# Users ranked from the longest list down, and the next group's first sort in front of the second chunk's product

## The chip, the cores and the metric

The kernel runs on one core of one Trainium2 chip. A time is the device time of one execution in microseconds; a timed result is the median of several executions. The engines are PE (matrix products), ACT (activations and copies), DVE (elementwise work, reductions, maxima), POOL (issues the indirect gathers) and SP (issues plain transfers and counts landings).

## The reference

A recommender scores 2048 users. Each user has 200 history entries, an id of a user table (25,000 rows), an id of an item table (62,500 rows) and some dense and categorical values. An id past a table's end reads that table's last row. The computation:

```python
hist = hist_W[history_seq]                       # (2048, 200, 64), table of 62,501 rows
t = i_emb[:, None, :]
feat = concat([hist, t, hist * t, hist - t])     # (2048, 200, 256)
h = relu(feat @ aW0 + ab0); h = relu(h @ aW1 + ab1)
scores = where(history_seq == 0, -1e9, (h @ aW2 + ab2)[..., 0])
pooled = einsum('bl,bld->bd', softmax(scores), hist)
x = concat([u_emb, i_emb, c_emb, d_emb, user_dense, item_dense, pooled])
y = sigmoid(relu(relu(x @ mW0 + mb0) @ mW1 + mb1) @ mW2 + mb2)
```

Item ids in the history run up to 500,000, so most entries are past the end and read the same last row. Only the others, some 48 of 200 for a user, name rows of their own.

## The kernel before, in words

Entries that read the last row are scored once per user and counted (`n_last`); only the other rows, the *list* of a user, are gathered. User row and item row are two more entries of the list unless they, too, are the last row of their table. All three tables stand in one table in device memory: user rows, item rows, history rows, and behind them 128 rows of padding spaced by 16.

Users are worked on in 16 groups of 128, one user to a partition. Partition p holds 16 users. Group 0 takes, of the partition's first two users, the one with the shorter history list. The other 1920 are ranked over the whole chip by the length of their lists (`level`, `same`, `above`, `rank0`, `tie_n`, `rank`) and cut into 15 groups, so that a group's lists are about equally long. A group is as long as its longest list (`reach`, `max_col`), in chunks of eight slots, at least six (`MIN_CHUNKS`); `plan` holds each group's chunks and first chunk, `slots_of` how many slots of a chunk are gathered. Ranks run from the shortest list up. Rank g*128 to g*128+127 is group g+1: `pick_group` (L1185) builds a 0/1 selection, PE multiplies users' histories by it (`permute`, L725 to L729), and ACT copies the result to `moved` and `side_all` (L631, L632, `moved_ready`).

**One chunk's way.** DVE turns a user's row numbers into *keys*, the negated row number, and with MAX8 (L954) takes the eight largest, writes the row numbers (L956) and the keys (L958), and overwrites the eight taken keys (L959, MATCH_REPLACE8) with a far negative value: that is `sort_step`. Keys below the padding's own key become the padding row of the partition. SP sends the row numbers of a chunk from `rows_all` to one of six index buffers (`refill`, L425), three chunks ahead of the chunk that has just landed. POOL issues one indirect gather per slot (L460): 128 rows of 64 floats into `hist_in`, six buffers. When a chunk has landed, SP says so (`landed`), and ACT copies it for PE (L540, `hist_pe`) and for DVE (L546, `rows_x`). PE transposes it, ACT evicts the transpose (L610, `hT`), DVE multiplies it by the item (`times_item`, L1065, `pT`), PE adds up the first layer (L713, L718, L793), ACT applies ReLU (L585, h1), PE and ACT the second layer (L803, L603), PE the scores (L825). DVE masks them and takes the running maximum (`softmax`, L1197 to L1204), ACT the exponential (L578), and DVE adds the weighted rows to the running sum (`sum_before`, L1074, L1079; `go_on` adds L1209).

**Order on DVE, written out by hand.** Chunk 0 of a group: masks, `times_item` for the next chunk, `softmax`. Chunk 1: `go_on`, `times_item` for chunk 2, `softmax`, then, when `moved_ready` says that the next group's users are there, `prepare` (L924 to L930, the keys), `count_last` (L940 to L949) and the next group's first two sorts. Chunk 2: `go_on`, the third sort, `times_item`, `softmax`, then the MLP's one-hot tables (L1252), the spread of the finished group's logits (L1261 to L1269) and the next selection (L1185). From chunk 3 on: `go_on`, one sort of the next group as long as it has chunks, `times_item`, `softmax`. Sorts that are still left run at the group's end. The last group has no next one; it fills the padding chunks (L1303) instead. Behind the last chunk come the final sum and the three-layer MLP.

**Setup.** SP loads ids and two users' histories first (`first`), then constants, histories, weights. DVE makes group 0's keys (L908 to L930), takes their eight largest (L967), sends six as slots 2 to 7 of chunk 0 (L968), counts, maps the ids, and writes slots 0 and 1 with user and item row, whether or not they are the last row (L1006). Then follow chunk 1's sort, ranking and plan, chunks 2 and 3, chunk 4 on; `v2` (L1172) splits the histories for the exact product.

Of the kernel before, what the change touches and what calls it, by code (L numbers as in the profile page):

```python
# [8 lines left out]
ALU = mybir.AluOpType  # L9
# [3 lines left out]
P = 128  # L13
# [11 lines left out]
FAR = -float(1 << 20)  # L25
PAD_STEP = 16
# [22 lines left out]
def const_columns(W, G1, NV):  # L49
    at, cols = 0, {}  # L50
    for name, n in (("ident", P), ("iota", P), ("levels", W + 1), ("earlier", G1 * G1), ("vocab", NV + 1),
                    ("lane", 1), ("below", 1), ("top", 1), ("span", 1), ("pad_row", 1),
                    ("pad_key", 1)):
        cols[name] = (at, at + n)
        at += n
# [3 lines left out]
def build(nc, a, out):  # L59
# [14 lines left out]
    LAST_KEY = -float(BASE + LAST)  # L74
# [24 lines left out]
    with ctx:  # L99
# [30 lines left out]
        c_pad_row, c_pad_key = of(cst, ccols, "pad_row"), of(cst, ccols, "pad_key")  # L130
# [89 lines left out]
        item_first = sb("item_first", [P, 1])  # L220
        has_last = sb("has_last", [P, 1])
# [658 lines left out]
        def _(dve):  # L880
# [19 lines left out]
            dve.memset(key[:, L:W], FAR)  # L900
            dve.memset(has[:, :], 1.0)
            dve.memset(has_not[:, :], 0.0)
            dve.memset(item_second[:, :], 1.0)
            dve.memset(item_first[:, :], 0.0)
# [17 lines left out]
            def prepare(g, src, zero, n0):  # L922
# [7 lines left out]
                dve.scalar_tensor_tensor(out=key[:, 0:L], in0=key_row[:, :], scalar=zero - BASE,  # L930
                                         in1=pad_row[:, :], op0=ALU.add, op1=ALU.add).then_inc(prep_step, 1)

            def send_far():

                dve.scalar_tensor_tensor(out=key[:, 0:L], in0=key_row[:, :], scalar=FAR, in1=key[:, 0:L],
                                         op0=ALU.mult, op1=ALU.add).then_inc(prep_step, 1)

            def count_last(g, n0):

                dve.tensor_scalar(key_row[:, :], key[:, 0:L], LAST_KEY, None, ALU.is_le).then_inc(prep_step, 1)  # L940
                dve.tensor_scalar(has[:, :], key[:, L:W], LAST_KEY, None, ALU.is_gt).then_inc(prep_step, 1)
# [9 lines left out]
            def sort_step(k, slots=None):  # L951
# [14 lines left out]
            dve.wait_ge(consts_loaded, 16)  # L966
            chain(dve.max(top8[:, :], key[:, 0:L]))  # L967
            dve.tensor_scalar(idx[0][:, 2:SLOTS], top8[:, 0:SLOTS - 2], c_pad_key, -1.0, ALU.max, ALU.mult  # L968
                              ).then_inc(first_rows, 1)
# [3 lines left out]
            chain(dve.tensor_scalar(top8[:, SLOTS - 2:SLOTS], top8[:, SLOTS - 2:SLOTS], 0.0, -FAR, ALU.mult, ALU.add))  # L973
            dve.tensor_scalar(key_row[:, :], key[:, 0:L], LAST_KEY, None, ALU.is_le).then_inc(prep_step, 1)
            dve.wait_ge(prep_step, 5)
            chain(dve.match_replace(key[:, 0:L], top8[:, :], key[:, 0:L], FAR))
            dve.sem_inc(sort_chain, 3)
            dve.sem_inc(sorting, 1)
# [19 lines left out]
            for k in range(2):  # L998
                dve.tensor_scalar(key_base[:, k, :], row_nat[:, k, :], -1.0, -float(k * NU), ALU.mult, ALU.add)
                ins = dve.tensor_scalar(key_far[:, k, :], row_nat[:, k, :], float(sizes[k] - 1),  # L1000
                                        FAR, ALU.is_equal, ALU.mult)
# [6 lines left out]
            chain(ins)  # L1008
            chain(dve.tensor_tensor(seen2[:, :], seen[:, 0, :], seen[:, 1, :], ALU.add))
# [478 lines left out]
```

## Time and profile before

| | |
|---|---|
| Median of 3 timed runs | 1038.0 us (1035.74 to 1039.56) |
| The profiled execution | 1039.37 us, span 1037.6 us |
| Granted TensorE clock, mean | 0.843 |
| Busy: PE, DVE, ACT, POOL | 756.9, 664.6, 403.8, 765.2 us |
| Gathers (L460) | 802 |
| DMA | 30.34 MB, 29 GB/s on the mean |

Busy time is the sum of an engine's instructions; register, branch, semaphore and DMA-issuing instructions don't count. In a row of the timeline stand start, duration, engine, line, operation, output and inputs, and in brackets the engine's idle time ahead of it with what ended it. "SPq" is a transfer issued from SP, "issue" a time in which the engine waited for nothing that the profile shows.

### The profile page before, as it was taken

To read this page: it belongs to the slowest core of one execution; us is meant where nothing else is said; L and a number is where in the kernel's file an instruction comes from. 1 tells how busy PE (TensorE), PEld (TensorE's weight loads), DVE (VectorE), ACT (ScalarE), POOL (GpSimd) and SP (SyncE) were. 2 spreads that over 40 slices of the span, in tenths; PEclk is the share of its full clock that TensorE was granted. 3 is DMA by queue.
4 is the path that set the end of the run, shared out by engine and by line. 5 is a ranking of instruction groups with operands and counts; after the bars stand their busy time and mean duration, and the time that the engine had idled before them with its cause. 6 is when DMAs were issued, how large, how long until landed. Compare 5 with 4: busy or idle time off the path is not lost.

```text
span 1037.6 us, 16968 instructions
## 1 busy us (share of the span) xinstructions
PE 756.9 (73%) x3410; PEld 416.8 (40%) x3411; DVE 664.6 (64%) x2010; ACT 403.8 (39%) x891; POOL 765.2 (74%) x809
## 2 busy tenths in 40 slices
PE   3667868687777777677868778886777766777676
PEld 1343434344343435243533435343353433434334
DVE  8776576767676766655666666656667466565533
ACT  4433443434343443343334444343344333432423
POOL 6777767777777777777777777777777777777772
PEclk9678898979897988888888978788689886887967
DMA  4111111111111111111111111111111111111110
GB/s 150 28 24 28 26 22 27 27 26 27 27 26 27 26 27 27 27 26 27 27 26 27 27 26 27 27 27 26 27 27 26 27 27 26 27 27 27 26 27 12
DMA packets 42986, 30.34 MB, mean 29 GB/s; under 512 B 29104, under 2 KB 29248, under 8 KB 42976
## 3 DMA queue, kind: packets, MB, share of 16 engines
q0 software_dynamic: 25664, 26.33, 14.5%
q1 hardware_dynamic: 17312, 3.91, 1.8%
q14 instruction: 8, 0.07, 0.0%
q8 instruction: 2, 0.03, 0.0%
HBM read 29.72 MB, written 0.01 MB: 29 GB/s over the span
## 4 chain that ended last, share of the span: by engine, by line
POOL 48%; issue 28%; PE 8%; DVE 6%; POOLq 5%; ACT 2%; DMA 1%; DVEq 1%; ACTq 0%; SPq 0%
POOL hist_in L460 48%; POOLq L484 3%; DMA hist_in<-in_table,idx 1%; PE psL L793 1%; PE psL L713 1%; PE psL L718 1%; PE psT L701 1%; DVE rows_x L1079 1%; DVE prod L1074 1%; ACT h L585 1%; PE psL L803 1%; PE psS L825 1%; DVE wide_f L1176 1%; PE psV L725 0%; PE psV L678 0%
## 5 line engine op out<-in xcount | busy, mean ns | idle before, releaser
L460 POOL DMA_INDIRECT hist_in<-in_table,idx x802 | 763.0, 951 | 258.2 <-issue 243.3
L713 PE MATMUL psL<-itemT,aw 128*128 (+1 forms) x214 | 147.6, 779 | 9.1 <-ACT itemT L551 9.1
L793 PE MATMUL psL<-pT,aw 128*128 128x512 f32 x214 | 134.5, 715 | 11.4 <-DVE pT L1065 11.4
L718 PE MATMUL psL<-hT,aw 128*128 128x512 f32 x214 | 142.7, 754 | 0.0
L1079 DVE TENSOR_REDUCE rows_x<-prod 128x585 f32 (+1 forms) x108 | 129.1, 1196 | 17.7 <-DVE prod L1074 17.7
L1065 DVE TENSOR_TENSOR pT<-psT,itemT 128x512 f32<-128x512 f32 x107 | 74.0, 692 | 93.9 <-ACT hT L610 76.3
L825 PEld LDWEIGHTS psS<-aw,h 128*128 128x128 f32 x428 | 74.3, 226 | 142.6 <-DVE rows_x L1079 76.0
L585 ACT ACTIVATE h<-psL,aw 128x512 f32<-128x512 f32 x107 | 73.6, 688 | 139.5 <-PE psL L793 138.9
L803 PE MATMUL psL<-h,aw 128*64 128x256 f32 x428 | 75.5, 433 | 67.3 <-ACT h L585 67.2
L825 PE MATMUL psS<-aw,h 128*128 128x4 f32 x428 | 67.1, 262 | 71.0 <-DVE rows_x L1079 46.6
L578 ACT ACTIVATE psS<-score,neg_max 128x9 f32<-128x9 f32 x107 | 29.1, 272 | 223.6 <-DVE neg_max L1204 223.6
L1074 DVE TENSOR_TENSOR prod<-rows_x,psS 128x585 f32<-128x585 f32 x108 | 82.6, 765 | 50.0 <-ACT psS L578 36.4
L701 PE MATMUL psT<-cst,hist_pe 128*128 128x128 f32 x428 | 81.3, 320 | 37.5 <-ACT hist_pe L540 35.9
L546 ACT ACTIVATE rows_x<-hist_in (+1 forms) x107 | 66.9, 625 | 63.0 <-DVE rows_x L1079 63.0
L540 ACT ACTIVATE hist_pe<-hist_in 128x512 f32 (+1 forms) x107 | 66.8, 624 | 55.8 <-SPq L445 55.7
L701 PEld LDWEIGHTS psT<-cst,hist_pe 128*128 128x128 f32 x428 | 54.1, 162 | 77.2 <-ACT hist_pe L540 75.4
L803 PEld LDWEIGHTS psL<-h,aw 128*64 128x64 f32 x428 | 22.4, 142 | 141.4 <-ACT h L585 140.9
L1197 DVE SCALAR_TENSOR_TENSOR score<-psS,aw,keep 128x8 f32<-128x8 f32 x107 | 23.7, 222 | 67.3 <-PE psS L825 67.3
L793 PEld LDWEIGHTS psL<-pT,aw 128*128 128x128 f32 x214 | 41.9, 224 | 60.2 <-DVE pT L1065 41.7
L610 ACT ACTIVATE hT<-psT 128x512 f32<-128x512 f32 x91 | 54.4, 598 | 24.5 <-PE psT L701 19.8
L725 PE MATMUL psV<-v,pick 128*128 128x234 bf16 x240 | 56.5, 266 | 5.8 <-DVE pick L1185 5.8
L603 ACT ACTIVATE h<-psL,aw 128x256 f32<-128x256 f32 x107 | 50.4, 471 | 17.2 <-PE psL L803 16.9
(241 smaller groups left out, 1043.9 us busy)
## 6 DMA issues: line engine op xcount, KB each, us to landing
hist_in<-in_table,idx POOLq DMA_INDIRECT x802, 2.5
idx<-rows_all SPq DMA_DIRECT2D x111, 4.0 KB
hist_nat<-in_history SPq DMA_DIRECT2D x2, 500.0 KB, 6.9
mw<-in_mlp SPq DMA_DIRECT2D x1, 658.5 KB, 8.4
aw<-in_attention SPq DMA_DIRECT2D x1, 420.5 KB, 7.9
hist_nat<-in_history SPq DMA_DIRECT2D x1, 400.0 KB, 5.7
cst<-in_consts SPq DMA_DIRECT2D x1, 349.5 KB, 3.3
side_nat<-in_side SPq DMA_DIRECT2D x1, 272.0 KB, 7.4
```

Source lines behind the costliest of these rows:

```text
L460: pool.indirect_dma_start(out=hist_in[:, p, j, :], out_offset=None, in_=a["table"], in_offset=bass.IndirectOffsetOnAxis(ap=idx[p][:, j:j + ...
L546: act.activation(dst, rows_of(at), ACT.Copy).then_inc(copied, 1)
L585: act.activation(h1[:, :], psL1[:, :], ACT.Relu, bias=b0).then_inc(h1_ready, 1)
L701: ins = pe.transpose(psT[:, q * P:(q + 1) * P], hist_pe[:, q * P:(q + 1) * P], ident)
L713: pe.matmul(psL1[:, :].rearrange("p (q n) -> p q n", q=PAIRS), w_item, item, start=True, stop=False)
L718: pe.matmul(psL1[:, :], w_hist, hT[:, :], start=False, stop=False)
L793: pe.matmul(psL1[:, :], w_prod, pT[:, :], start=False, stop=True).then_inc(l1_done, 1)
L803: ins = pe.matmul(psL2[u * 2 * H2:(u + 1) * 2 * H2, 0:2 * P], w1, h1[:, u * 2 * P:(u + 1) * 2 * P], start=True, stop=True)
L825: ins = pe.matmul(dst, h2[:, q * P:(q + 1) * P], w2.rearrange("p (u e) -> p u e", u=2), start=True, stop=True)
L1065: dve.tensor_tensor(pT[:, :].rearrange("p (q n) -> p q n", q=PAIRS), psT[:, :].rearrange("p (q n) -> p q n", q=PAIRS), item, ALU.mult).the ...
L1074: dve.tensor_tensor(prod[:, :, :], rows_x[:, bass.ds(other, 1), :, :].rearrange("p o j f -> p (o j) f"), e9.rearrange("p (j o) -> p j o", ...
L1079: dve.tensor_reduce(rows_x[:, bass.ds(half, 1), SLOTS, :].rearrange("p o f -> p (o f)"), prod[:, :, :].rearrange("p j f -> p f j"), AX.X, ...
```

## The change

The table is reversed and has no padding rows behind it: row r becomes row TOP - r. A key is now the new row number itself, positive for a real row; 0 is the last history row, and an entry that reads the last row is pushed to the negated padding row of its partition (`c_far`, 1 + 1171 p; for user and item `c_side_far`). Taken keys become -1 (`GONE`). The row number is the key's absolute value, written as max(key, -key). So a slot without an entry reads row 1 (from a taken key) or the partition's padding row. Thresholds and masks follow.

Ranks run from the longest list down: `rank` and `limit` change sign, nothing else in the plan does. Group 0 stays the first group.

In setup, slots 0 and 1 come from a second maximum over all keys, user and item among them; the first eight taken by the first maximum are marked as before. User and item rows that are the last one take no slot, which the count of group 0 follows (`has_sum`). Some counting moves behind chunk 1's sort. The wait for the constants moves behind the first maximum.

In the loop, chunk 1's `times_item` and `softmax` move behind the next group's `prepare`, `count_last` and first sort, and its second sort comes last.

```diff
@@ prepare, send_far, count_last
-                dve.scalar_tensor_tensor(out=key[:, 0:L], in0=key_row[:, :], scalar=zero - BASE,
+                dve.scalar_tensor_tensor(out=key[:, 0:L], in0=key_row[:, :], scalar=zero + LAST,
...
-                dve.scalar_tensor_tensor(out=key[:, 0:L], in0=key_row[:, :], scalar=FAR, in1=key[:, 0:L],
+                dve.scalar_tensor_tensor(out=key[:, 0:L], in0=key_row[:, :], scalar=c_far, in1=key[:, 0:L],
...
@@ sort_step
-                dve.tensor_scalar(rows_all[:, flat] if slots is None else slots, top8[:, :], c_pad_key, -1.0,
-                                  ALU.max, ALU.mult).then_inc(sorted_, 1)
+                dve.scalar_tensor_tensor(out=rows_all[:, flat] if slots is None else slots, in0=top8[:, :], scalar=-1.0,
+                                         in1=top8[:, :], op0=ALU.mult, op1=ALU.max).then_inc(sorted_, 1)
...
-                dve.match_replace(key[:, :], top8[:, :], key[:, :], FAR).then_inc(sort_chain, 1)
+                dve.match_replace(key[:, :], top8[:, :], key[:, :], GONE).then_inc(sort_chain, 1)
@@ setup
-            dve.wait_ge(consts_loaded, 16)
             chain(dve.max(top8[:, :], key[:, 0:L]))
...
+            dve.wait_ge(consts_loaded, 16)
             send_far()
-            chain(dve.tensor_reduce(n_last[:, 0:1], key_row[:, :], AX.X, ALU.add))
-            dve.tensor_scalar(level[:, 0:1], n_last[:, 0:1], -2.0, 2.0 * L + 4.0 - W, ALU.mult, ALU.add)
...
-            own_keys = key_base[:, :, 0:1].rearrange("p k o -> p (k o)")
-            dve.tensor_scalar(idx[0][:, 0:2], own_keys, -1.0, None, ALU.mult).then_inc(sorted_, 1)
-            dve.tensor_scalar(vals_all[:, 0:2], own_keys, 1.0, None, ALU.mult)
             chain(ins)
+            chain(dve.tensor_tensor(key[:, L:W], key_base[:, :, 0:1].rearrange("p k o -> p (k o)"),
+                                    key_far[:, :, 0:1].rearrange("p k o -> p (k o)"), ALU.add))
+            dve.tensor_scalar(has[:, :], key[:, L:W], 0.0, None, ALU.is_gt)
+            dve.wait_ge(prep_step, 6)
+            chain(dve.max(top8[:, :], key[:, :]))
+            dve.scalar_tensor_tensor(out=idx[0][:, 0:2], in0=top8[:, 0:2], scalar=-1.0, in1=top8[:, 0:2],
+                                     op0=ALU.mult, op1=ALU.max).then_inc(sorted_, 1)
+            dve.tensor_scalar(vals_all[:, 0:2], top8[:, 0:2], 1.0, None, ALU.mult)
+            chain(dve.tensor_scalar(top8[:, 2:SLOTS], top8[:, 2:SLOTS], 0.0, TAKEN, ALU.mult, ALU.add))
+            chain(dve.match_replace(key[:, :], top8[:, :], key[:, :], GONE))
...
             sort_step(1, idx[1][:, :])
+            chain(dve.tensor_reduce(n_last[:, 0:1], key_row[:, :], AX.X, ALU.add))
+            dve.tensor_scalar(has_not[:, :], has[:, :], -1.0, 1.0, ALU.mult, ALU.add)
+            dve.tensor_tensor(has_sum[:, :], has[:, 0:1], has[:, 1:2], ALU.add)
+            chain(dve.tensor_tensor(item_second[:, :], has[:, 0:1], has[:, 1:2], ALU.mult))
+            chain(dve.tensor_tensor(has_sum[:, :], has_sum[:, :], n_last[:, 0:1], ALU.subtract))
+            dve.tensor_scalar(level[:, 0:1], has_sum[:, :], 2.0, 2.0 * L - W, ALU.mult, ALU.add)
+            chain(dve.tensor_tensor(item_first[:, :], has[:, 1:2], item_second[:, :], ALU.subtract))
@@ rank
-            chain(dve.tensor_scalar(rank[:, :], rank_down[:, :], -1.0, G1 * P / 2.0 - 1.0, ALU.mult, ALU.add))
+            chain(dve.tensor_scalar(rank[:, :], rank_down[:, :], G1 * P / 2.0, None, ALU.add))
@@ the loop over groups, chunk 1
                 go_on(t, odd, even)
-                times_item(g, t + 1)
-                softmax(t, 1)
                 dve.wait_ge(moved_ready, g + 2)
...
                     sort_step(next_before + 0)
-                    sort_step(next_before + 1)
...
+                times_item(g, t + 1)
+                softmax(t, 1)
+                with dve.If(g < G - 1):
+                    sort_step(next_before + 1)
@@ lay_out
-        [w["user_W"], w["item_W"], w["hist_W"], np.zeros((P * PAD_STEP, D), f)], axis=0)}
+        [w["user_W"], w["item_W"], w["hist_W"]], axis=0)[::-1].copy()}
...
-    limit = G1 * P / 2 - P * (np.arange(G) * 1.0)
+    limit = P * (np.arange(G) - 1.0) - G1 * P / 2
```

## Rows read from the trace of the kernel before

**Rows 1.** The page, part 4: chain of waits, shares by engine

```profile
POOL 48%; issue 28%; PE 8%; DVE 6%; POOLq 5%; ACT 2%; DMA 1%; DVEq 1%; ACTq 0%; SPq 0%
```

**Rows 2.** Stretches: length, busy us (and instructions) per engine, TensorE clock, DMA share

```profile
7.75:1010.14 1002.39, 739.85 (x3345) 406.32 (x3347) 649.12 (x1955) 392.28 (x867) 755.47 (x794) 0.85 0.16 28
1010.14:1037.60 27.46, 17.08 (x67) 10.47 (x63) 10.05 (x23) 9.91 (x21) 7.56 (x8) 0.72 0.08 12
```

**Rows 3.** POOL's waits: releaser, us in total, times, longest

```profile
POOL hist_in L460 <- issue: 243.3, 790, 1.4
POOL hist_in L460 <- DMA idx<-rows_all: 7.1, 2, 5.3
```

**Rows 4.** Timeline of POOL (start, duration)

```profile
50.67 2.88 POOL L460 DMA_INDIRECT hist_in<-in_table,idx  x1 [0.30 <-issue]
...
80.35 0.95 POOL L460 DMA_INDIRECT hist_in<-in_table,idx  x1 [0.30 <-issue]
...
137.93 0.95 POOL L460 DMA_INDIRECT hist_in<-in_table,idx  x1 [5.25 <-DMA idx<-rows_all]
```

**Rows 5.** Timeline of ACT: copies of landed chunks, and one h1

```profile
68.54 0.62 ACT L540 ACTIVATE hist_pe<-hist_in 128x512 f32 x1
...
161.55 0.62 ACT L540 ACTIVATE hist_pe<-hist_in 128x512 f32 x1
...
215.78 0.62 ACT L540 ACTIVATE hist_pe<-hist_in 128x512 f32 x1
...
981.86 0.63 ACT L540 ACTIVATE hist_pe<-hist_in 128x512 f32 x1
...
989.28 0.69 ACT L585 ACTIVATE h<-psL,aw 128x512 f32<-128x512 f32 x1 [1.19 <-PE psL L793]
...
1011.71 0.63 ACT L540 ACTIVATE hist_pe<-hist_in 128x512 f32 x1 [1.84 <-SPq L445]
...
1018.15 0.62 ACT L540 ACTIVATE hist_pe<-hist_in 128x512 f32 x1
```

**Rows 6.** Timeline of DVE: first sorts of groups 1 and 2

```profile
74.97 0.37 DVE L954 MAX8 top<-key 128x8 f32<-128x202 f32 x1
...
134.48 0.37 DVE L954 MAX8 top<-key 128x8 f32<-128x202 f32 x1 [0.15 <-DVE item_first L949]
```

**Rows 7.** DVE: three timeline rows of setup and group 0, two groups by line

```profile
49.42 3.31 DVE L1172 TENSOR_TENSOR v<-wide_f,v 128x3000 bf16<-128x3000 f32 x1
...
68.39 0.14 DVE L1209 TENSOR_SCALAR score<-neg_max 128x1 f32<-128x1 f32 x1
...
72.06 0.35 DVE L924 TENSOR_SCALAR key_wrap<-moved 128x200 f32<-128x200 f32 x1
...
L959 DVE MATCH_REPLACE8 key<-top,key 128x202 f32<-128x202 f32 x106 | 39.1, 369 | 0.0
L954 DVE MAX8 top<-key 128x8 f32<-128x202 f32 x106 | 38.7, 365 | 8.4 <-DVE key L959 3.3 <-DVE item_first L949 1.7 <-issue 1.3
```

**Rows 8.** DVE, groups by line: small instructions

```profile
L956 DVE TENSOR_SCALAR rows_all<-top,cst 128x8 f32 x103 | 26.9, 261 | 15.3 <-DVE top L954 7.1
...
L1201 DVE TENSOR_TENSOR score<-score,pen 128x8 f32<-128x8 f32 x107 | 18.1, 169 | 8.9
```

**Rows 9.** Timeline of DVE, ACT and PE, second chunk of group 4

```profile
286.85 0.19 ACT L632 ACTIVATE side_all<-psV 128x34 f32 x1
287.09 0.13 DVE L1209 TENSOR_SCALAR score<-neg_max 128x1 f32<-128x1 f32 x1
...
290.22 0.69 DVE L1065 TENSOR_TENSOR pT<-psT,itemT 128x512 f32<-128x512 f32 x1 [3.00 <-ACT hT L610]
...
291.68 0.32 DVE L924 TENSOR_SCALAR key_wrap<-moved 128x200 f32<-128x200 f32 x1 [0.15 <-issue]
...
293.00 1.02 PE L793 MATMUL psL<-pT,aw 128*128 128x512 f32 x2
...
295.84 0.37 DVE L954 MAX8 top<-key 128x8 f32<-128x202 f32 x1
```

More of the change, by code:

```diff
@@ L24 @@
 SIDE_TAIL = 4
-FAR = -float(1 << 20)
-PAD_STEP = 16
+GONE = -1.0
+TAKEN = 1.0e6
 def attention_columns(D, H1, H2):
@@ L73, in build @@
     BASE = NU + NI
-    LAST_KEY = -float(BASE + LAST)
+    TOP = BASE + LAST
     DUMMY = 2
@@ L129, in build @@
         c_span = of(cst, ccols, "span")
-        c_pad_row, c_pad_key = of(cst, ccols, "pad_row"), of(cst, ccols, "pad_key")
+        c_pad_row, c_far = of(cst, ccols, "pad_row"), of(cst, ccols, "far")
+        c_side_far = of(cst, ccols, "side_far")
         scan = plan_c[:, 0:2 * G + 1]
@@ L899, in _ @@
             dve.memset(logits[:, :], 0.0)
[L900 to L904, printed above, removed]
             chain(dve.memset(cd_T[:, :], 0.0))
@@ L929, in prepare @@
                 dve.wait_ge(prep_step, n0 + 3)
-                dve.scalar_tensor_tensor(out=key[:, 0:L], in0=key_row[:, :], scalar=zero - BASE,
+                dve.scalar_tensor_tensor(out=key[:, 0:L], in0=key_row[:, :], scalar=zero + LAST,
                                          in1=pad_row[:, :], op0=ALU.add, op1=ALU.add).then_inc(prep_step, 1)
             def send_far():
-                dve.scalar_tensor_tensor(out=key[:, 0:L], in0=key_row[:, :], scalar=FAR, in1=key[:, 0:L],
+                dve.scalar_tensor_tensor(out=key[:, 0:L], in0=key_row[:, :], scalar=c_far, in1=key[:, 0:L],
                                          op0=ALU.mult, op1=ALU.add).then_inc(prep_step, 1)
             def count_last(g, n0):
-                dve.tensor_scalar(key_row[:, :], key[:, 0:L], LAST_KEY, None, ALU.is_le).then_inc(prep_step, 1)
-                dve.tensor_scalar(has[:, :], key[:, L:W], LAST_KEY, None, ALU.is_gt).then_inc(prep_step, 1)
+                dve.tensor_scalar(key_row[:, :], key[:, 0:L], 0.0, None, ALU.is_le).then_inc(prep_step, 1)
+                dve.tensor_scalar(has[:, :], key[:, L:W], 0.0, None, ALU.is_gt).then_inc(prep_step, 1)
                 dve.wait_ge(prep_step, n0 + 6)
@@ L972, in _ @@
                                      op0=ALU.mult, op1=ALU.add).then_inc(swapped, 1)
-            chain(dve.tensor_scalar(top8[:, SLOTS - 2:SLOTS], top8[:, SLOTS - 2:SLOTS], 0.0, -FAR, ALU.mult, ALU.add))
-            dve.tensor_scalar(key_row[:, :], key[:, 0:L], LAST_KEY, None, ALU.is_le).then_inc(prep_step, 1)
+            chain(dve.tensor_scalar(top8[:, SLOTS - 2:SLOTS], top8[:, SLOTS - 2:SLOTS], 0.0, TAKEN, ALU.mult, ALU.add))
+            dve.tensor_scalar(key_row[:, :], key[:, 0:L], 0.0, None, ALU.is_le).then_inc(prep_step, 1)
             dve.wait_ge(prep_step, 5)
-            chain(dve.match_replace(key[:, 0:L], top8[:, :], key[:, 0:L], FAR))
-            dve.sem_inc(sort_chain, 3)
-            dve.sem_inc(sorting, 1)
+            chain(dve.match_replace(key[:, 0:L], top8[:, :], key[:, 0:L], GONE))
+            dve.wait_ge(consts_loaded, 16)
             send_far()
-            chain(dve.tensor_reduce(n_last[:, 0:1], key_row[:, :], AX.X, ALU.add))
-            dve.tensor_scalar(level[:, 0:1], n_last[:, 0:1], -2.0, 2.0 * L + 4.0 - W, ALU.mult, ALU.add)
             sizes = (NU, NI, NC_, ND)
@@ L1459, in lay_out @@
     put(cst, cols, "span", every, np.full((1, 1), 2 * NH - 1))
-    pad_rows = NU + NI + NH + PAD_STEP * np.arange(P)[:, None]
+    top = NU + NI + NH - 1
+    pad_rows = 1 + np.arange(P)[:, None] * (top // P)
     put(cst, cols, "pad_row", every, pad_rows)
-    put(cst, cols, "pad_key", every, -pad_rows)
+    put(cst, cols, "far", every, -pad_rows)
+    put(cst, cols, "side_far", every, -pad_rows - np.array([[top - NU + 1, top - NU - NI + 1]]))
     made["consts"] = cst
     t = G * -(-W // SLOTS) + RING + DEPTH
-    limit = G1 * P / 2 - P * (np.arange(G) * 1.0)
+    limit = P * (np.arange(G) - 1.0) - G1 * P / 2
     made["plan_consts"] = np.concatenate(
```

24 lines of the change are left out of this document (13 added, 11 removed).

## The prediction

> **What bounds the kernel now.** I read the chain of waits first, because it names the engine that sets the end: POOL's indirect gathers and the "issue" gap ahead of each hold 76% of the span [rows 1]. Then the stretches: from the first gather at 7.75 us to the end of the gather that completes the last full chunk at 1010.14, POOL runs 794 gathers in 1002.39 us, 27.46 us are left behind it, and 7.75 lie before [rows 2]. A gather is 0.951 us (755.47/794) and a gap of 0.308 (243.3/790) [rows 2, 3], so one slot of 128 rows costs 1.25 us on POOL. Then POOL's waits: apart from the gaps it waited for indices twice, 7.1 us together [rows 3]. The timeline places the long one, 5.25 us, at 137.93, in front of the first gather of group 2 and, early on, one gather of 2.88 us at 50.67 [rows 4]. The other wait (1.9 us) is after 1010.14, among padding gathers that nobody waits for.
>
> So the end is: start of the gathers + number of gathers to the last full chunk x 1.25 + what stops POOL + the tail. Everything else is cover. How good the cover is, the copies of a landed chunk (L540) tell: the copy for the first chunk of group 2 starts at 161.55, 14 us after its last gather (137.93 + 8 x 1.25 - 0.3 = 147.6), while the one at 1011.71 starts 1.57 us after its gather (1010.14), which is the landing time alone [rows 2, 4, 5]. Early on the compute side lags, later it waits for POOL.
>
> **Slots, counted.** From the reference's inputs, the longest list of each group now is 56 (group 0), then 42, 43, 44, 45, 46, 47, 48, 49, 49, 50, 51, 52, 53, 55, 67. The sum is 797, with five padding chunks of one slot 802, the count of gathers on the page. Groups 1 to 7 are raised to six chunks, the total is 107. The same 15 groups come in reverse order after the change, still 107 chunks. Group 0 falls from 56 to 54, since a user or item that is the clamped last row no longer takes a slot. In all 795 slots. The last full chunk is number 105 in both orders (of 0 to 106): ahead of its end stand 797-3 = 794 gathers now, and 795-2 = 793 after. Of the two slots saved only one is in front of the tail: **-1.25 us**.
>
> **The wait at 137.93.** Group 1 has six chunks and compute was late from the setup, so the sort of group 2's first indices (MAX8 at 134.48) came when POOL already stood there; from that MAX8 to the gather it took 3.45 us [rows 4, 6]. After the change group 1 has nine chunks, 84 us on POOL instead of 53, and its second chunk, where the next keys are sorted, lies about 80 us ahead of the place where POOL needs them; compute at its latest lagged by some 31 us (the copy of chunk 2 at 68.54 [rows 5], its last gather ended at 7.75 + 24 x 1.25 - 0.3 = 37.5). At the end of the kernel, where the six-chunk groups go, the lag is small. Both edits, order and earlier sort, remove this wait: 5.25 less the normal gap, **-4.95 us**. Bounds: all of it, or nothing if another takes its place (rival C).
>
> **First boundary.** POOL reaches chunk 7 two slots sooner: 80.35 - 2.5 = 77.85 [rows 4]. By the 3.45 us above, the MAX8 must start by 74.4. Today it starts at 74.97 [rows 6], which would be a new wait of 0.6 us, and more with a longer setup. The setup on DVE grows: added are a second MAX8 (0.37), a second match-and-replace (0.37), and about eleven small instructions, most in a dependent chain, at the 0.17 us of a small one such as L1201; the reduction for the last-row count only moves; two semaphore increments and their gap move too, and two small index writes and five memsets (under the wait for the first load) go [rows 7, 8]. I sum 0.74 + 1.9 - 0.3 = 2.4 us (the 0.3 for what goes) of delay for all that DVE does later (bounds 1.2 and 3.2). Against it stands the move: keys and first sort now start right behind L1209 (68.39 + 0.14) instead of at 72.06, that is 3.4 us sooner [rows 7]. MAX8 at 74.97 - 3.4 + 2.4 = 74.0: 0.4 us to spare, **0** (bounds 0 and +0.5). The first eight slots, and chunks 1 to 3 with their indices made in setup, have their margins: POOL needs the two side slots 6 x 1.25 after 7.75, at 15.3, the write is at some 13; the first gather still waits for the first MAX8, whose chain keeps its length.
>
> **One slow gather.** The gather at 50.67 began under a 3.31 us DVE subtraction (L1172, from 49.42 to 52.73) and ended 0.82 us after it [rows 4, 7]. After, the subtraction starts at 51.8 and meets another phase of the 1.25 us raster: the held gather starts between 0 and 1.25 us behind it and loses between 1.9 and 3.1 us, today 1.9. I take **+0.5** (bounds 0 and +1.2).
>
> **The tail.** Now the last full chunk is the eighth of nine; from its copy (1011.71) to the next and last copy (1018.15) pass 6.44 us [rows 5]. After, it is the fifth of six, just behind the fourth, in which DVE also builds the next selection (L1185), finds ids and spreads logits. The same place in today's last group, also without a next group to sort for: copy at 981.86, h1 of that chunk at 989.28 + 0.69, behind which the next copy could start: 8.1 us [rows 5]. **+1.7** (bounds 0, if the extra DVE work hides, and +4, if the group starts late). It starts on time if groups 13 and 14, with 44 and 43 slots (55.1 and 53.9 us on POOL), are not slower in compute: six chunks that did not wait took 215.78 - 161.55 = 54.2 us [rows 5]. That is level, before the gain of the move.
>
> **The move, per group.** Now DVE finishes L1209 at 287.23 and idles 3.00 us until the second product at 290.22, for which PE is ready only at 293.00; keys and sorts run from 291.68, the second sort starting at 295.84 [rows 9]. Keys and first sort (4.16 us) move into that idle time, since the permuted rows (L632, 286.85 + 0.19) are there. The product ends at about 292.1, still before PE's 293.00. So it costs 0 where PE covers it, and sets DVE about 3 us ahead in the third chunk. In a kernel bound by POOL that is slack, not time: 0. If the cover were gone, it is 4.16 us per group (rival D).
>
> **The index write.** It becomes a two-input instruction with both inputs in SBUF (L956, 103 times, 0.261 us). An instruction of that kind, L1201, already runs 107 times at 0.169 us [rows 8], and all 794 gathers together are only about 5 us above their undisturbed 0.945 us (755.47 - 794 x 0.945): I take 0, the row that it is nearest to (bounds 0 and 27, all of L956's 26.9 us added to the gathers). The Trainium skill, "SBUF — State Buffer", section "Who interferes with whom", says that a DVE instruction with two SBUF inputs contends with a GpSimd instruction that reads SBUF. The held gather under L1172 agrees in kind; by the rule each of the 103 could hold a gather (rival E).
>
> **The sum.** On the span of the profiled execution: 1037.6 - 4.95 - 1.25 + 0 + 0.5 + 1.7 = 1033.6, so -4.0 us. That execution took 1039.37 with 1.8 us around the span; the median of the three timed runs is 1038.0, 1.4 below it. I take the difference from the median: **1034.0 us**, -0.39%. The measurement of this kernel tells about 0.5%, 5.2 us, from no change, so this is "same", near its lower edge.
>
> **Rivals.**
> A, the forecast, 1034.0, its own range 1031.5 to 1036.5: chance 0.50.
> B, the tail does not grow and the slow gather keeps its phase: 1038.0 - 6.2 = 1031.8. For it: DVE is 3 us ahead after the move; against: in today's last group DVE has no sorting either and the 8.1 us stand. Chance 0.26.
> C, the wait only moves to the first boundary: if the second chunk's keys don't run as early as I think (the permuted rows late) the MAX8 stands at 74.97 + 2.4 = 77.4, 3.0 us late: 1037. For it: only 0.4 us of margin; against: L632 precedes L1209 in the rows. Chance 0.11.
> D, slower: the sort in front of the product lengthens compute by its whole 4.16 us, 54.2 + 4.2 = 58.4 us for six chunks. It decides as soon as that exceeds a group's gathers, and the short groups now come last, where no later slack pays it back: 46, 45, 44 and 43 slots give 57.6, 56.4, 55.1, 53.9, so 0.8 + 2.0 + 3.3 + 4.5 = 10.6 us into the tail: 1044.6. For it: the new order; against: DVE's idle 3.00 us and PE's 293.00. Chance 0.09.
> E, the index writes hold gathers: half of the 26.9 us makes 1047, all of it 1061; for it the one held gather, against it L1201: 0.02.
> F, slower or same: absent slots now all read table row 1 where each partition had its own (up to 127 of 128 partitions in the last slots of the longest group, and in slot 42 of the last). No row shows a gather from one row. The longest group stands where compute lags by 10 to 15 us, which hides a late landing; the last partial chunk lands some 4 us before its copy can start. Within 1034 to 1038: 0.02.
>
> **Chances and range.** Faster by over 0.5% (below 1032.8): most of B and a fifth of A, 0.32. Slower by over 0.5% (above 1043.2): two thirds of D and E, 0.08. Within: 0.60. The range 1030.5 to 1039.0 takes in A, B, C and F.
>
> **What would show it.** POOL's gathers: 800, no index wait over 1 us before the tail; a short wait at about 78 us would be C. The gather under L1172: 2.9 to 4.1 us. MAX8 of group 1's first chunk near 74.0, and the key instructions right behind L1209 in every group, with the second product about 1 us later than hT. Copies in the last group at the landing time up to chunk 4, then 8 us to the last copy. Copies later and later through the last four groups would be D; many gathers above 1.0 us would be E. The prediction is wrong if the span moves by under 1 or over 7 us.

## The result, and the profile after

The change makes the kernel 0.16% faster: 1035.39 us (1033.64 to 1038.05, median of 20 runs) against 1037.18 (1034.12 to 1039.56, 20 runs), a ratio of 0.9984 with the 95% interval 0.9976 to 0.9992. It lies within the 0.5% that the prediction called no change, and 1.4 us above the predicted 1034.0; by the medians the gain is 1.8 us where 4.0 were forecast. The profiled execution took 1035.53 us, with a span of 1033.8 us and a mean granted clock of 0.839.

The page's chain of waits, then two stretches, up to the end of the gather that completes the last full chunk and behind it (columns as in [rows 2]):

```profile
POOL 49%; issue 27%; PE 9%; DVE 6%; POOLq 4%; ACT 2%; DMA 1%; DVEq 1%; ACTq 0%; SPq 0%
```

```profile
7.67:1005.99 998.32, 735.53 (x3343) 407.85 (x3343) 641.73 (x1961) 390.40 (x867) 757.05 (x793) 0.84 0.17 28
1005.99:1033.75 27.76, 17.28 (x69) 10.63 (x68) 14.13 (x28) 10.16 (x22) 6.61 (x7) 0.73 0.09 11
```

POOL still sets the end [rows 1]. It runs 793 gathers instead of 794 in front of the tail [rows 2]; the tail, counted in the same way, is 27.76 us long, against 27.46. Behind its first gather POOL's waits (releaser, us in total, times, longest) hold no index wait any more where [rows 3] had 7.1 us: the 0.3 below is an ordinary gap, and the wait for ACT is among padding gathers in the tail:

```profile
POOL hist_in L462 <- issue: 244.6, 792, 1.4
...
POOL hist_in L462 <- ACT rows_x L548: 3.0, 3, 2.4
...
POOL hist_in L462 <- DMA idx<-rows_all: 0.3, 1, 0.3
```

What POOL lost instead stands in the timeline of setup (POOL and DVE), to be set beside [rows 4, 7]:

```profile
17.73 1.22 DVE L1032 TENSOR_TENSOR same<-level,cst 128x1015 bf16<-128x1015 f32 x1
17.81 1.97 POOL L462 DMA_INDIRECT hist_in<-in_table,idx  x1 [0.30 <-issue]
...
51.56 3.27 DVE L1180 TENSOR_TENSOR v<-wide_f,v 128x3000 bf16<-128x3000 f32 x1
51.60 4.05 POOL L462 DMA_INDIRECT hist_in<-in_table,idx  x1 [0.30 <-issue]
...
80.05 0.94 POOL L462 DMA_INDIRECT hist_in<-in_table,idx  x1 [0.30 <-issue]
```

Two gathers are now held under DVE instructions with two inputs, one of 1.97 us and one of 4.05, where one of 2.88 us was [rows 4]. (A gather is called held below for as long as it lasts beyond its undisturbed 0.945 us.) The first gather of group 1, at 80.05, waits for nothing.

**The ledger.** Every span below is the start of the first gather, plus 0.945 us for each gather to the last full chunk, plus 0.303 us for each gap, plus four columns worked out from the traces: what POOL waited beyond those gaps, what gathers lasted beyond 0.945 us ("held"), from that last gather's end to the copy of its chunk, and from this copy to the end. The sums of the columns give the span to within 0.1 us; the first gather starts at 7.55 to 7.83 us.

| kernel | span | gathers | waits | held | to copy | copy to end |
|---|---|---|---|---|---|---|
| before, first trace | 1037.6 | 794 | 6.64 | 5.14 | 1.57 | 25.84 |
| before, again | 1035.8 | 794 | 5.87 | 4.02 | 1.56 | 26.03 |
| after | 1033.8 | 793 | 1.29 | 7.66 | 1.83 | 25.93 |
| after, again | 1034.2 | 793 | 1.48 | 8.78 | 1.95 | 25.06 |
| order alone | 1032.0 | 795 | 1.39 | 4.15 | 1.61 | 25.37 |
| order alone, again | 1036.8 | 795 | 1.48 | 5.20 | 1.65 | 28.97 |
| move alone | 1032.6 | 794 | 1.40 | 4.43 | 1.63 | 26.70 |
| move and order | 1033.7 | 795 | 1.46 | 5.00 | 1.62 | 25.99 |
| after without the move | 1035.5 | 793 | 4.10 | 6.38 | 1.83 | 26.06 |
| after, old order | 1036.4 | 792 | 2.72 | 6.78 | 4.29 | 26.84 |
| the same, subtraction split | 1037.1 | 792 | 5.83 | 5.19 | 4.02 | 26.25 |
| before, one padding row | 1037.1 | 794 | 4.69 | 3.48 | 4.46 | 26.09 |
| move and order, one padding row | 1033.1 | 795 | 1.33 | 4.33 | 1.86 | 25.96 |
| move, subtraction split | 1030.4 | 794 | 1.40 | 3.11 | 1.55 | 26.05 |

Some 1.4 us of waits are the ordinary spread of the gaps. From the second trace of before (1037.58 us, nearer to its median than the first) to the mean of the two of after: waits -4.5, one slot -1.25, held +4.2, the rest -0.3. That is -1.8 us, which is the difference of the medians. Of the +4.2, 2.2 are the long holds (4.1 us in two gathers against 1.9 in one), 1.0 are some 35 gathers that lose 0.03 to 0.3 us each (4.05 against 3.07 us in all), and 1.0 is a lengthening of every other gather by 1.3 ns; by as much two executions of one kernel differ, so that last part is no effect of the change.

### The profile page after: what moved, and what is told of

The parts are those of the page before. It is cut to its first block, busy times and chain, and to the rows that moved or that the text cites. A ratio compares the mean times of both kernels' runs of the same rounds, so it can differ in the third digit from the quotient of the medians.

```text
span 1033.8 us, 16989 instructions
## 1 busy us (share of the span) xinstructions
PE 752.8 (73%) x3410; PEld 418.5 (40%) x3411; DVE 661.2 (64%) x2016; ACT 402.1 (39%) x891; POOL 765.8 (74%) x807
## 4 chain that ended last, share of the span: by engine, by line
POOL 49%; issue 27%; PE 9%; DVE 6%; POOLq 4%; ACT 2%; DMA 1%; DVEq 1%; ACTq 0%; SPq 0%
POOL hist_in L462 49%; POOLq L486 3%; PE psL L715 2%; PE psL L795 1%; PE psL L720 1%; DMA hist_in<-in_table,idx 1%; PE psT L703 1%; ACT h L587 1%; PE psS L827 1%; PE psL L805 1%; DVE wide_f L1184 1%; ACT hist_pe L542 0%; PE psV L778 0%; POOLq L491 0%; PE psV L680 0%
## 5 line engine op out<-in xcount | busy, mean ns | idle before, releaser
L720 PE MATMUL psL<-hT,aw 128*128 128x512 f32 x214 | 140.6, 744 | 0.0
L795 PE MATMUL psL<-pT,aw 128*128 128x512 f32 x214 | 130.2, 694 | 13.2 <-DVE pT L1073 13.1
L1073 DVE TENSOR_TENSOR pT<-psT,itemT 128x512 f32<-128x512 f32 x107 | 74.0, 692 | 70.9 <-ACT hT L612 49.6
L703 PE MATMUL psT<-cst,hist_pe 128*128 128x128 f32 x428 | 83.4, 326 | 47.8 <-ACT hist_pe L542 46.6
(247 smaller groups left out, 1037.6 us busy)
```

What stands on the lines that cost most here:

```text
L703: ins = pe.transpose(psT[:, q * P:(q + 1) * P], hist_pe[:, q * P:(q + 1) * P], ident)
L720: pe.matmul(psL1[:, :], w_hist, hT[:, :], start=False, stop=False)
L795: pe.matmul(psL1[:, :], w_prod, pT[:, :], start=False, stop=True).then_inc(l1_done, 1)
L1073: dve.tensor_tensor(pT[:, :].rearrange("p (q n) -> p q n", q=PAIRS), psT[:, :].rearrange("p (q n) -> p q n", q=PAIRS), item, ALU.mult).the ...
```

## The experiments

**Both kernels once more.** One execution each; no edit. The first trace of before took 1039.37 us, close to the longest of the 20 timed executions (1039.56), so the size of its wait was in doubt.

> The kernel before once more, unchanged. Theory 1 (the wait of 5.25 us in the first trace was a long one; its usual size is about 3 us, since the median of the executions of before lies 2.2 us under the traced one): the wait ahead of group 2's first gather is 2 to 4.5 us here and the span is shorter by the same amount. Rival (the wait is always about 5.2 us and the missing gain went elsewhere): 5.0 to 5.5 us again, span 1037 to 1038.

> The changed kernel once more, unchanged, to see where its executions differ (1033.6 to 1038.1 over 20). Theory 2 (short groups at the end are level with compute, so what compute is late there goes into the end): the gathers up to the last full chunk end within 1 us of 1006.0, and the copy of that chunk comes 1 to 4 us later than the 1.8 us behind its gather seen first. Rival (the gathers themselves vary, held by DVE in setup): the gathers end 1 us or more away from 1006.0 and the copy is 1.6 to 1.9 us behind.

Measured: 1037.58 and 1036.0 us. In before the wait at group 2 is 3.85 us long instead of 5.25, with another of 1.26 at the next group:

```profile
136.33 0.94 POOL L460 DMA_INDIRECT hist_in<-in_table,idx  x1 [3.85 <-DMA idx<-rows_all]
```

The two held gathers of after are there again, 1.96 and 4.05 us. They belong to the kernel, not to one execution. The gathers end at 1007.17, 1.2 us later than in the first trace, and the copy stands 1.95 us behind them: nearer to the second expectation's rival than to its theory of a late copy.

**The order alone, and the move alone.** The edits in short form:

```
 # order alone, in before
-rank = rank_down * -1 + (G1 * P / 2 - 1);  limit = G1 * P / 2 - P * g
+rank = rank_down + G1 * P / 2;             limit = P * (g - 1) - G1 * P / 2
```
```
 # move alone, in before: chunk 1 of a group
-times_item(g, t + 1); softmax(t, 1)
 prepare ... count_last ... sort_step(next_before)
-sort_step(next_before + 1)
+times_item(g, t + 1); softmax(t, 1)
+sort_step(next_before + 1)
```

> Before with the two signs of the ranking turned (longest list first), nothing else. Theory 1: no wait for indices at any group boundary, because group 1 has nine chunks; the first boundary is as in before (first sort at about 75.0, gather at 80.3, no wait). The tail is that of the changed kernel or up to 1.7 us longer. Time 2 to 4 us below before. Rival 1 (the earlier sort removes the wait, not the order): a wait of 2 us or more remains. Rival 2 (short groups last make the tail longer): from the copy of the last full chunk to the end 27.6 us against 25.9, time 1 to 2 us below before.

> Before with chunk 1's product and softmax behind the next keys and first sort, nothing else; short lists first as before. Theory 1: the first sort of group 2 comes about 3.4 us earlier, so the wait of 5.25 us shrinks to 0 to 2 us, and the time falls by 2 to 3.5 us without the new order. Rival (the sort in front of the product delays compute by its own length, 4.2 us per group): the wait stays at 4 to 6 us, since compute is later by as much, and the time is that of before or more.

Measured: the order alone 0.9990 (0.9978 to 1.0002), about 1 us instead of the 2 to 4 expected and not clear of nothing; the move alone 0.9962 (0.9947 to 0.9977). Either by itself takes the wait at group 2 away; in the move's timeline POOL goes on at 132.97 after 0.31 us, and 794 gathers are done at 1004.27 instead of 1008.17 and 1010.14:

```profile
132.97 0.94 POOL L460 DMA_INDIRECT hist_in<-in_table,idx  x1 [0.31 <-issue]
```

The move alone is worth more than the whole change, though the two intervals just touch (0.9977 and 0.9976). That it costs compute nothing holds nearly: the product's matmuls waited for DVE 13.1 us in after against 11.4 before, 107 chunks together, and POOL never felt it. DVE's idle time ahead of the product sank from 93.9 to 70.9 us (rows by line, before and after):

```profile
L1065 DVE TENSOR_TENSOR pT<-psT,itemT 128x512 f32<-128x512 f32 x107 | 74.0, 692 | 93.9 <-ACT hT L610 76.3 <-DVE key L959 12.2 <-DVE rows_x L1281 4.8
```

```profile
L1073 DVE TENSOR_TENSOR pT<-psT,itemT 128x512 f32<-128x512 f32 x107 | 74.0, 692 | 70.9 <-ACT hT L612 49.6 <-DVE key L956 16.2 <-DVE rows_x L1289 4.5
```

**The order alone, once more.** Its first trace had a span of 1032.0 us, too short for its median of 1035.73.

> The turned ranking alone once more (its first trace had a span of 1032.0 us, its median time is 2 us above that execution). Theory 2: gathers end at about 1005.0 again, the copy of the last full chunk is up to 4 us later than the 1.6 us seen first. Rival: a wait for indices or for a free buffer of 1 us or more somewhere before 1005.

Measured: 1038.57 us, span 1036.8. Neither the late copy nor the wait that was expected came: POOL is only 1.2 us later than in the first trace, and its chunk is copied 1.65 us behind it. 3.6 us are lost behind that copy, 1.2 up to the last copy and 2.4 from there. In the last chunk, from the copy to the second layer's matmuls (columns as in [rows 2]; first and second execution):

```profile
1012.59:1017.79 5.20, 4.26 (x18) 2.10 (x18) 3.42 (x8) 3.17 (x7) 2.03 (x3) 1.00 0.08 14
```

```profile
1015.02:1022.60 7.58, 6.65 (x18) 3.45 (x19) 3.27 (x8) 3.17 (x7) 1.89 (x2) 0.66 0.06 10
```

The same 18 matmuls, but the granted clock is 0.66 instead of 1.00: at 1.2 GHz for a part of this stretch, at 2.4 GHz all through in the other. In the 12 us from 1000 to 1012 both had a clock of 1.00, with PE busy for 8.3 us in the slower and 9.2 in the faster, so no reason for the fall is to be read from that. DVE's and ACT's times differ little (3.27 and 3.42 us; 3.17 both). Only in front of the end does PE's speed count, since POOL sets the time before that, and where the slow stretch falls differs from execution to execution. The ascending kernels' tails vary too (25.84 to 26.84), but this +2.4 us behind the last copy came up in this one trace alone: in the other thirteen the last copy stands 19.39 to 19.41 us before the end. How often it comes up can't be said.

**Move and order together, without the rest.** Both diffs above.

> Before with the moved sort and the turned ranking, without the second maximum and without the reversed table. Theory 2 (order costs at the end what the move has won, since short groups last leave compute no slack): 1 to 3 us above the move alone, that is 1034.5 to 1036.5, about the changed kernel's time. Rival (the setup of the changed kernel is what it lost against the move alone): within 1 us of the move alone, 1032.5 to 1034.5.

Measured: 0.9987 (0.9976 to 0.9997), the theory's amount, but not at the theory's place: from the last full chunk's gather to the end this trace is 0.7 us shorter than that of the move alone. The gains don't add, since both remove the same wait. Against the move alone the order gives back some 2.6 us (0.9987 - 0.9962): 1.25 are the 795th gather that now stands ahead of the last full chunk; the other 1.3 are within the uncertainty of the two ratios, and no row shows them.

**After without the move.** The move undone in after.

> The changed kernel with chunk 1's product and softmax put back in front of the next keys; order, second maximum and reversed table stay. Theory 1 (the move matters only at the first boundary): MAX8 of group 1's first chunk at 76.5 to 77.5 instead of 73.4, a wait of 0.3 to 2 us at the first gather of group 1, time 0 to 2 us above the changed kernel. Rival (the move also keeps the tail short, by setting DVE ahead in the last group): from the copy of the last full chunk to the end 1.5 us or more longer than the 26.0 us of the changed kernel.

Measured: 1.0016 (1.0007 to 1.0026). A wait stands at the first boundary:

```profile
82.76 0.94 POOL L462 DMA_INDIRECT hist_in<-in_table,idx  x1 [3.02 <-DMA idx<-rows_all]
```

The sort (MAX8) began at 77.17, its indices left at 77.98 and had landed at 81.28, 3.30 us later; for the gather at 137.93 in before that took 1.36 us. So with the longer setup the move is needed: it carries 0.32% of after's time (1.0016 to 0.9984). The tail stays as it was (26.06 us from copy to end), against the rival.

**After with the old order.** My theory by now was that the order costs 2 to 2.5 us, and the second maximum and the reversed table nothing that matters. This run refutes it.

```
-rank = rank_down + G1 * P / 2;             limit = P * (g - 1) - G1 * P / 2
+rank = rank_down * -1 + (G1 * P / 2 - 1);  limit = G1 * P / 2 - P * g
```

> After, with the users ranked from the shortest list upwards as before (only the rank's sign and the limits put back): move, second maximum and reversed table without the new order. Both saved slots then stand ahead of the tail: 792 gathers to the last full chunk. Theory (the descending order costs some 2 to 2.5 us at the end, and the longer setup's held gathers eat the saved slots): move alone had a span of 1032.6 with 4.4 us of holds; here 2.5 us fewer by slots, 2.3 to 4.4 us more by holds, none or up to 0.8 us of a wait at the second boundary near 131: span 1032 to 1034, ratio to before 0.995 to 0.998, about 2 us below after. Rival (the new order costs nothing, the second maximum and its setup cost the 2 to 2.5 us): ratio 0.998 to 0.999, like after, with holds or a wait of 3 us and more that shows.

Measured: 1.0001 (0.9989 to 1.0012), above both. Against the move alone its span is 3.75 us longer: two slots -2.5, waits +1.3, held +2.4, and +2.7 us from the last gather to the copy of its chunk, a place neither theory named. With the old order the longest group stands last, its late slots are nearly all absent, and absent slots of this kernel read one table row. The next two runs show what that costs.

**One padding row, in before.** A single row for all absent slots was rival F of the prediction, and it can be had alone:

```
-pad_rows = NU + NI + NH + PAD_STEP * np.arange(P)[:, None]
+pad_rows = np.full((P, 1), NU + NI + NH)
```

> Before, with one and the same padding row of the table for all 128 partitions where each had its own: absent slots then all read one row, as in after. Nothing else changed. Theory (a gather from one row lands later, but has cover): 0 us, ratio 0.998 to 1.002, packets of the gathers with mostly absent slots at some 300 ns instead of 95. Rival (reads of one row hold POOL or the copy of a landed chunk): gathers above 1.3 us in the last slots of the groups, or the last copy later than 6.4 us behind the one before it; 2 us and more, ratio above 1.002.

Measured: 1.0043 (1.0027 to 1.0060). POOL's gathers are as short as ever, but what they fetch lands late. The eight microseconds in which the last slots are fetched, here and in the move alone, which has a row for each partition (windows, columns as in [rows 2]; DMA share and GB/s at the end):

```profile
1000.00:1008.00 8.00, 4.45 (x14) 1.66 (x13) 3.27 (x7) 2.03 (x4) 5.92 (x7) 0.90 0.50 22
```

```profile
996.00:1004.00 8.00, 6.01 (x18) 2.94 (x18) 3.33 (x7) 2.98 (x6) 6.17 (x7) 0.79 0.12 29
```

The gathers issued there landed 4.5 us behind their issue in the one, 2.4 in the other (medians). And ACT's copy of the last full chunk, whose last gather ended at 1006.50 here and at 1004.27 in the other:

```profile
1010.96 0.63 ACT L540 ACTIVATE hist_pe<-hist_in 128x512 f32 x1 [6.43 <-SPq L445]
```

```profile
1005.90 0.63 ACT L540 ACTIVATE hist_pe<-hist_in 128x512 f32 x1 [3.23 <-SPq L445]
```

The DMA engines are busy four times as long (0.50 against 0.12) and move less. The mean packet of a gather took 630 to 770 ns in the last slots of that chunk and the padding chunks behind it, 53 to 70 in the other. The copy begins 4.46 us behind the gather instead of 1.63: 2.8 us on the path. The ratio asks for 4.4 (2.8 to 6.2); the rest no row shows, the profiled execution being the fastest of the kernel's five.

**One padding row where the longest group comes second.** The same edit in the kernel with move and order.

> Before with the move and the new order, and one padding row for all 128 partitions: absent slots all read one table row, but the longest group (up to 67 slots, nearly all absent at its end) now comes second, near 160 us, where the copy of a landed chunk has 5 us and more to spare, not last. Theory (the order hides the late landings): 0 to 1 us against the same kernel with a row for each partition, ratio 0.997 to 1.000; the copy of the last full chunk 1.6 to 2 us behind its gather, against 4.46 us in the kernel with one padding row and the old order; packets still slow, landings at 5 us in the second group. Rival (one row costs by itself, at any place, through POOL or the queue): ratio 1.002 and more, as in the old order, with more gathers above 1.0 us or waits for indices of over 1 us.

Measured: 0.9982 (0.9971 to 0.9992), against 0.9987 with a row for each partition. The new order hides it: the copy of the last full chunk starts 1.86 us behind its gather. In after the longest group's absent slots are fetched at 155 to 164 us (landings up to 6 us behind the gather's end), where the copies start 10.2 and 12.0 us behind theirs.

The same pair of kernels shows a second effect of the single row. An index transfer (by its packets, from issue to the last one) takes 1.34 us in the median of every trace. Sent while the longest group's absent slots are fetched, near 163 us, it took 4.44 us with one row and 1.34 with a row for each partition; sent during group 0's last slots, near 72 and 75 us, 2.32 and 2.54 against 1.61 and 1.69. In before with one padding row it took 2.98 us at 75.7, in before itself 1.3 to 1.8 (two traces, 75 to 78 us).

**Splitting the subtraction that holds a gather.** First in the kernel with the move alone, then in after with the old order (3000 columns there too, as the rows show, and not the 2025 of its expectation):

```
-chain(tensor_tensor(v2[:, :, 0:L], z_nat, v1[:, :, 0:L], subtract))
+for q in range(0, G1, 3):
+    ins = tensor_tensor(v2[:, q:q+3, 0:L], z_nat[:, q:q+3], v1[:, q:q+3, 0:L], subtract)
+chain(ins)
```

> Before with the moved sort (as in the move alone), and the 3.31 us subtraction of setup (L1172) in five pieces of 600 columns. Theory (a gather that starts under a DVE instruction with two SBUF inputs is held until that instruction ends): no gather of 2.88 us any more, the longest there at most 1.7 us, time 0.5 to 2 us below the move alone. Rival (pieces back to back hold it as long as one): a gather of 2.5 us or more remains, time as the move alone.

> The same, with the subtraction of 2025 columns in the setup cut into five pieces of three groups each. Theory: the gather held for 4.05 us in after loses less than 0.4 us, so 2 to 3 us less than the kernel beside it, minus what of it a wait at a boundary takes back: span 1029.5 to 1032, ratio 0.993 to 0.996. Rival (the time that POOL gains in the setup is lost to an index wait at the first or second boundary, since the sorts come no sooner): a wait of 1.5 to 3 us near 80 or 131 and a ratio like the kernel beside it, 0.995 to 0.998.

Measured: 0.9952 (0.9939 to 0.9966) with the move alone, the best of all: 1033.41 us, and its interval lies below that of after. The same place, POOL and DVE:

```profile
49.60 3.57 DVE L1173 TENSOR_TENSOR v<-wide_f,v 128x600 bf16<-128x600 f32 x5
...
50.83 1.08 POOL L460 DMA_INDIRECT hist_in<-in_table,idx  x1 [0.30 <-issue]
```

One gather of 2.88 us became two of 1.08 (the other at 52.21); DVE takes 0.3 us longer. Against the move alone (0.9962) the gain is not separated in the timed runs; in the traces it is -1.3 us held. Another -0.7 is in the tail, where TensorE's granted clock between the last two copies was 0.74 here and 0.63 there; nothing ties that to the split.

In after with the old order the split gave nothing, 1.0007 (0.9997 to 1.0016), as its rival had said. The gather lasted 1.56 us instead of 4.05, but POOL then stood at both boundaries:

```profile
79.17 0.94 POOL L462 DMA_INDIRECT hist_in<-in_table,idx  x1 [1.54 <-ACT hist_pe L542]
...
135.00 0.94 POOL L462 DMA_INDIRECT hist_in<-in_table,idx  x1 [3.56 <-DMA idx<-rows_all]
```

At the first boundary it isn't the sort that is late (73.82): the indices, sent at 74.62, had landed at 77.79, 3.17 us later instead of 1.36, while group 0's last slots were being fetched from one row. The row names ACT's copy, but that had ended at 78.55; the gather starts 1.38 us behind the landing of its indices, as gathers do at the other index waits (1.2 to 1.5). At the second boundary the sort began 0.3 us later than in the kernel without the split and its indices took 2.27 us instead of 1.37, so the gather started 1.1 us later there (135.00 against 133.87): what POOL had gained was lost in waiting.

## Why the prediction was right, and where it was not

The time, the range and the class held. On the span of the profiled executions the sum came out at 1033.6 us and the trace says 1033.8, but two terms were wrong in opposite directions, so that this agreement is luck. Between typical executions the gain is 1.8 us, less than half of the 4.0 forecast. By its steps:

- **The wait at 137.93, -4.95.** It went, with the earlier sort and with the order alike. The traces of before have 5.8 and 5.1 us of such waits at groups 2 and 3; but the single number came from a long execution (1039.37 us, the median of 20 being 1037.18), and the whole column of waits is 6.64 there against 5.87 in the second: some 0.8 us too much for the median. The prediction did set its difference from the median, but from that of three runs, 0.8 us above that of twenty.
- **Slots, -1.25.** Right: 800 gathers, 793 in front of the tail. (Groups 1 to 7 need six chunks by their own lengths, 42 to 48 slots; none is raised. The total of 107 is the same.)
- **First boundary, 0.** It held, but by luck. MAX8 of group 1 began at 73.44 (74.0 was forecast), and there is no wait at 80.05. But the indices landed 2.93 us behind their issue (74.25 to 77.18) instead of 1.36, which rival F did not price, and POOL came 2.2 us later than reckoned, by the two held gathers. Had POOL come at 78.35 (77.85 + 0.5), it would have waited some 0.2 us, with 1.4 us from landing to gather (an estimate from these figures). Rival C's 3.0 us without the early keys was met by 3.02 in the kernel without the move, though by other amounts: POOL came some 2 us later than reckoned, and sort to gather took 5.6 us instead of 3.45, 1.9 of them by the slow landing.
- **One slow gather, +0.5: the step that failed.** The gather under the subtraction took 4.05 us, within the 2.9 to 4.1 that was given, so +1.17. A second one appeared at 17.81, +1.02, which the prediction did not look for: setup's `same` (L1032) and the gathers shifted against each other. In before the same instruction began at 15.49, 0.02 us behind the start of a gather, and held nothing; in after it began 0.08 us ahead of one. So the two long holds cost +2.2 where +0.5 stood with a bound of +1.2. With the small ones the held time goes from 4.0 and 5.1 us to 7.7 and 8.8; how much of that is the change's own is worked out below the ledger.
- **The tail, +1.7: the other failed term.** From copy to copy 6.53 us, as in [rows 5], so +0.1. Where I took the 8.1 us from, the copy (981.86) did not wait for a landing and the selection (982.08) ran behind it; here the copy waits 1.69 us for its landing, and the selection has 0.67 us left. ACT's and DVE's timeline in after:

```profile
1006.34 2.15 DVE L1193 TENSOR_TENSOR pick<-rank,psM 128x1920 bf16<-128x1920 f32 x1
1007.82 0.63 ACT L542 ACTIVATE hist_pe<-hist_in 128x512 f32 x1 [1.69 <-SPq L447]
...
1014.35 0.62 ACT L542 ACTIVATE hist_pe<-hist_in 128x512 f32 x1
```

  In before the selection began 0.22 us behind the copy, here 1.48 ahead of it: those 1.7 us are all that I had added, hidden under the wait for POOL. Three traces of the new order with a granted clock of 1.00 between the two copies bear it out: the selection began 0.73, 1.30 and 1.63 us ahead of the copy (move and order with one padding row, order alone, after again), and the last copy came 6.56, 5.98 and 5.67 us behind it, so 7.28 to 7.30 us from the selection's start each time. That the tail does not grow was the first half of rival B.
- **The move, 0.** Right in its effect. From group 4 on the keys start 0.2 to 1.2 us behind the permuted rows' copy, and the second product ends 0.5 to 1.0 us behind PE's last matmul on hT instead of ahead of it, all of it under POOL's cover (rows by line above). Rival D's late groups did not come: the last group's copies stand 1.8 us behind their gather.
- **The index write, 0.** Right. The new two-input form is even shorter, and the 90 gathers of after that ran beside such a write lasted 0.944 us on the mean (0.946 for the 97 of before), so nothing like 27 us is added:

```profile
L953 DVE SCALAR_TENSOR_TENSOR rows_all<-top 128x8 f32 x103 | 17.3, 168 | 15.0 <-DVE top L951 4.8
```

  The Trainium skill, "SBUF — State Buffer", section "Who interferes with whom", says that a DVE instruction with two SBUF inputs contends with a GpSimd instruction that reads SBUF. The long subtractions agree (4.05, 2.88, and 1.08 when cut in five); the 103 writes of eight elements held nothing that can be measured. The last section has the reason.
- **Rival F, one row.** Its mechanism is real and its place was judged rightly: with the longest group early, the late landings have cover, and the effect on the last copy is nil. Its bound was not: in the old order it costs 0.43%, and it slows the index transfers in either.

What the parts are worth, then: the move -0.38%; the order at most 0.2% by itself, and 0.25% lost on top of the move; the second maximum and the reversed table nothing where the order covers the single row (two slots, -2.5 us, against the long holds, +2.2, and some smaller ones), 0.39% lost where it doesn't. In the change they come to -0.16%.

## What to carry to other kernels

Where one engine sets the end, keep a ledger of that engine: its count, its waits, its held instructions, and the landing of its last piece; and take it from two traces of the kernel before, or one whose time is the median. Two edits that remove the same wait must be priced together, and a setup that grows on another engine must be laid against the bound engine's raster (here a gather every 1.25 us), where each long DVE instruction with two inputs in SBUF can hold a transfer. Slots that carry nothing should still read rows of their own, or stand where a late landing has cover.

## What the hardware showed beyond that

- A gather on POOL that begins while DVE runs an instruction with both inputs in SBUF ends 0.81 to 0.83 us behind that instruction: 52.73 to 53.55 in before, 54.83 to 55.65 and 18.95 to 19.78 in after. This holds for all 266 such gathers of the 14 traces that began 0.03 us or more into an instruction of 200 to 3000 columns, 0.35 to 3.3 us long, with more than 0.14 us of it left. Two more things follow from the rows. The small holds of the loop have the same cause, the next group's key instructions and masks: in after, for example, a key instruction of 0.43 us from 265.10 and a gather of 1.13 us from 265.21. And a gather lasts 0.945 us anyway, so an instruction with less than 0.12 us left costs nothing (0.945 - 0.82, an estimate); the 0.168 us of an index write can hardly hold one.
- With one input in PSUM the same does not happen. Some 2100 gathers began under `times_item`, the weighted sum's product, the one-hot tables or the selection (up to 2.15 us long), and all took 0.940 to 0.957 us. Cutting the long subtraction into five left holds of 0.14 us each on two gathers with the move alone.
- Reads of one 256-byte row by nearly all 128 partitions make a gather's packets some ten times as long (up to 770 ns against 53 to 70), and its last packet ends 4 to 6 us behind the gather instead of 1.1, while the gather on POOL stays at 0.945 us. The delay shows at the copy of the chunk, and in index transfers sent meanwhile: 4.44 us instead of 1.34.
